# Two steps to an instruction on VectorE in the edge passes of a two-layer graph network

### What does this kernel compute?

```python
# layer 0, over N nodes and 50,000 edges sorted by dst (H = 4 heads, D = 64)
enh = node_features + 0.1 * query_emb[None, :]
Q, K, V = [(enh @ W + b).reshape(N, H, D) for W, b in ((Wq, bq), (Wk, bk), (Wv, bv))]
rel = rel_w[edge_relations]                      # 64 relations
mod_k = K[src] + 0.2 * rel[:, None, :]
scores = jnp.einsum('ehd,ehd->eh', Q[dst], mod_k) / D ** 0.5
seg_max = jax.ops.segment_max(scores, dst, num_segments=N)
ex = jnp.exp(scores - seg_max[dst])
denom = jax.ops.segment_sum(ex, dst, num_segments=N)
w = ex / denom[dst]
agg = jax.ops.segment_sum(w[:, :, None] * V[src], dst, num_segments=N)
...
# layer 1, the same per (dst, edge type): 6 types, keys and values already multiplied by the type's matrices
key_e = k_rel[edge_type, edge_src]
val_e = v_rel[edge_type, edge_src]
att = (q[edge_dst] * key_e).sum(-1) * rel_pri[edge_type] / jnp.sqrt(jnp.float32(dk))
seg = edge_dst * r + edge_type
...
hsum = jax.ops.segment_sum(w[:, :, None] * val_e, seg, num_segments=S)
```

### Which lines change?

Relation add, multiply and reduction work on steps j and j+1 in one instruction where j is even and both belong to the same batch; of the 11 steps of a batch one stays single. The slot of the even step then has none of the three, and the slot of the odd one has them for both. The one-hot of the sums is built for two steps in every second slot, with a ring of four steps in place of three. The query look-ups of an even and an odd step lie in neighbouring banks of one PSUM tensor, and the relation rows of two steps share a bank. In layer 0 the relation one-hot has 64 rows, with three matmuls by the three bfloat16 parts of the relation table, where before a 128-row one covered two parts and a 64-row one the third. Partitions 64 to 127 get half the step data in layer 0. The step data are loaded after the pass's set-up on VectorE. The scores have another layout.

```diff
@@ -120,7 +120,7 @@
-        self.meta = dram("meta", [2, STEPS, 2 * EW], BF)
+        self.meta = dram("meta", [STEPS, 2 * EW], BF)
@@ -554,8 +553,6 @@
-            t.done(nc.vector.tensor_copy(metab[:, :, 2, :], dloc[:, :, :]))
-            t.done(nc.vector.tensor_scalar(metab[:, :, 3, :], EF[:, 2, :, :], float(NREL), None, ALU.add))
@@ -1073,7 +1070,7 @@
-HOTA = 3
+HOTA = 4
@@ -1105,7 +1102,7 @@
-        S = sb("S", [128, 2, 2, H, G], FP)
+        S = sb("S", [128, 2, H, G, 2], FP)
@@ -1116,10 +1113,9 @@
-        relf = sb("relf", [2 * NREL, DK], FP) if layer == 0 else None
-        relp = sb("relp", [2 * NREL, 3, DK], BF) if layer == 0 else None
-        rel = sb("rel", [2 * NREL, DK], BF) if layer == 0 else None
-        psQ = [ctx.enter_context(nc.psum_tensor(f"{L}psQ{s}", [128, 512], FP)) for s in range(2)]
+        relf = sb("relf", [NREL, DK], FP) if layer == 0 else None
+        relp = sb("relp", [NREL, 3, DK], BF) if layer == 0 else None
+        psQ = ctx.enter_context(nc.psum_tensor(L + "psQ", [128, 2, 512], FP))
@@ -1159,11 +1155,21 @@
-        def key_part(j):
-            return kv[:, j % KVRING, :, 0:D]
+        def key_part(j, n):
+            return kv[:, j % KVRING:j % KVRING + n, :, 0:D].rearrange("p s f d -> p (s f) d")
...
+        def relation_part(j, n):
+            at = (j % 2) * 2 * DK
+            return psR[(j // 2) % 2][:, at:at + n * 2 * DK].rearrange("p (f e) -> p f e", e=DK)
+        def in_pair(j):
+            return j % G != 0 if j % 2 else j % G != G - 1
@@ -1181,16 +1187,15 @@
-                for n in range(2):
-                    sp.dma_start(relf[n * NREL:(n + 1) * NREL, :], rel_w).then_inc(rel_loaded, 16)
+                sp.dma_start(relf[:, :], rel_w).then_inc(rel_loaded, 16)
...
-                for a in range(2 if layer == 0 else 1):
-                    rows = slice(a * 64, a * 64 + 64) if layer == 0 else slice(0, 128)
-                    sp.dma_start(meta[rows, p % ring, :, :],
-                                 g.meta[a, 2 * p:2 * p + 2, 0:MW].partition_broadcast(rows.stop - rows.start)) \
+                for a, width in ((0, MW), (1, EW)):
+                    rows = slice(a * 64, a * 64 + 64)
+                    sp.dma_start(meta[rows, p % ring, :, 0:width],
+                                 g.meta[2 * p:2 * p + 2, 0:width].partition_broadcast(64)) \
@@ -1200,6 +1205,7 @@
+            sp.wait_ge(start_ready, 1)
@@ -1268,14 +1274,14 @@
-                if j >= 2:
-                    pe.wait_ge(key_ready, j - 1)
+                if j >= 4:
+                    pe.wait_ge(key_ready, 2 * (j // 2) - 2)
...
-                    out = psR[j % 2][:, f * DK:(f + 1) * DK]
-                    nc.tensor.matmul(out, hot[:, (j // 2) % HOTP, j % 2, cols], rel[:, :], start=True, stop=False)
-                    ins = nc.tensor.matmul(out, hot[0:NREL, (j // 2) % HOTP, j % 2, cols], relp[0:NREL, 2, :],
-                                           start=False, stop=True)
+                    out = relation_part(j, 1)[:, f, :]
+                    for n in range(3):
+                        ins = nc.tensor.matmul(out, hot[0:NREL, (j // 2) % HOTP, j % 2, cols], relp[:, n, :],
+                                               start=(n == 0), stop=(n == 2))
@@ -1298,7 +1304,7 @@
-                                                  S[:, b % 2, f, :, :].rearrange("p h k -> p (h k)"), g.eye(128))
+                                                  S[:, b % 2, :, :, f].rearrange("p h k -> p (h k)"), g.eye(128))
@@ -1318,7 +1324,7 @@
-                    pe.wait_ge(hota_ready, j + 1)
+                    pe.wait_ge(hota_ready, j // 2 + 1)
@@ -1336,14 +1342,13 @@
-                dve.wait_ge(rel_loaded, 32)
+                t.done(nc.vector.memset(meta[64:128, :, :, EW:2 * EW], -1.0))
+                dve.wait_ge(rel_loaded, 16)
...
-                t.done(nc.vector.tensor_copy(rel[0:NREL, :], relp[0:NREL, 0, :]))
-                t.done(nc.vector.tensor_copy(rel[NREL:2 * NREL, :], relp[NREL:2 * NREL, 1, :]))
@@ -1359,34 +1364,37 @@
-                dve.wait_ge(meta_loaded[p % ring], (32 if layer == 0 else 16) * (p // ring + 1))
+                dve.wait_ge(meta_loaded[p % ring], 32 * (p // ring + 1))
...
-            def add_relation(j):
-                keys = by_head(key_part(j))
-                dve.wait_ge(gathered[j % KVRING], 32 * (j // KVRING + 1))
-                dve.wait_ge(relation_ready, j + 1)
-                r = psR[j % 2][:, 0:2 * DK].rearrange("p (f e) -> p f e", f=2)
-                nc.vector.tensor_tensor(keys, keys, r.unsqueeze(2).to_broadcast([128, 2, H, DK]), ALU.add) \
-                    .then_inc(key_ready, 1)
-            def multiply(j):
-                keys = key_part(j)
+            def gathers(j, n):
+                for i in range(j, j + n):
+                    dve.wait_ge(gathered[i % KVRING], 32 * (i // KVRING + 1))
+            def add_relation(j, n):
+                keys = by_head(key_part(j, n))
+                gathers(j, n)
+                dve.wait_ge(relation_ready, 2 * (j // 2) + 2)
+                nc.vector.tensor_tensor(keys, keys, relation_part(j, n).unsqueeze(2).to_broadcast([128, 2 * n, H, DK]),
+                                        ALU.add).then_inc(key_ready, n)
+            def multiply(j, n):
+                keys = key_part(j, n)
...
-                    dve.wait_ge(key_ready, j + 1)
+                    dve.wait_ge(key_ready, j + n)
...
-                    dve.wait_ge(gathered[j % KVRING], 32 * (j // KVRING + 1))
-                dve.wait_ge(query_ready, j + 1)
-                nc.vector.tensor_tensor(keys, keys, psQ[j % 2][:, :].rearrange("p (f d) -> p f d", f=2), ALU.mult) \
-                    .then_inc(prod_ready, 1)
-            def reduce(j):
-                dve.wait_ge(prod_ready, j + 1)
-                nc.vector.reduce_sum(S[:, (j // G) % 2, :, :, j % G], by_head(key_part(j)), axis=AX.X) \
-                    .then_inc(score_ready, 1)
+                    gathers(j, n)
+                dve.wait_ge(query_ready, j + n)
+                nc.vector.tensor_tensor(keys, keys, psQ[:, j % 2:j % 2 + n, :].rearrange("p s (f d) -> p (s f) d", f=2),
+                                        ALU.mult).then_inc(prod_ready, n)
+            def reduce(j, n):
+                dve.wait_ge(prod_ready, j + n)
+                nc.vector.reduce_sum(S[:, (j // G) % 2, :, j % G:j % G + n, :].rearrange("p h k f -> p (k f) h"),
+                                     by_head(key_part(j, n)), axis=AX.X).then_inc(score_ready, n)
@@ -1395,12 +1403,13 @@
-                    dve.wait_ge(sum_ready, j - HOTA + 1)
-                nc.vector.tensor_tensor(hota[:, j % HOTA, :, :],
-                                        g.iota[:, :].unsqueeze(1).to_broadcast([128, 2, PE_ROWS]),
-                                        g.ecol[:, j, :].unsqueeze(2).to_broadcast([128, 2, PE_ROWS]),
-                                        ALU.is_equal).then_inc(hota_ready, 1)
+                    dve.wait_ge(sum_ready, j - HOTA + 2)
+                nc.vector.tensor_tensor(hota[:, j % HOTA:j % HOTA + 2, :, :].rearrange("p s f n -> p (s f) n"),
+                                        g.iota[:, :].unsqueeze(1).to_broadcast([128, 4, PE_ROWS]),
+                                        g.ecol[:, j:j + 2, :].rearrange("p s f -> p (s f)").unsqueeze(2)
+                                        .to_broadcast([128, 4, PE_ROWS]), ALU.is_equal).then_inc(hota_ready, 1)
@@ -1411,9 +1420,9 @@
-                s = S[:, b % 2, :, :, :]
-                nc.vector.tensor_tensor(s, s, g.ncol[:, b * G:(b + 1) * G, :].rearrange("p k f -> p f k")
-                                        .unsqueeze(2).to_broadcast([128, 2, H, G]), ALU.add).then_inc(masked, 1)
+                s = S[:, b % 2, :, :, :].rearrange("p h k f -> p h (k f)")
+                nc.vector.tensor_tensor(s, s, g.ncol[:, b * G:(b + 1) * G, :].rearrange("p k f -> p (k f)")
+                                        .unsqueeze(1).to_broadcast([128, H, 2 * G]), ALU.add).then_inc(masked, 1)
@@ -1472,21 +1481,25 @@
                 if at_slot(k, 0) is not None:
                     one_hot(k)
                 j, w, a = at_slot(k, SCORE), at_slot(k, WEIGH), at_slot(k, ACC)
-                if j is not None and layer == 0:
-                    add_relation(j)
+                n = 0
+                if j is not None:
+                    n = (2 if j % 2 else 0) if in_pair(j) else 1
+                if n and layer == 0:
+                    add_relation(j + 1 - n, n)
                 if w is not None:
                     if w >= DRAIN:
                         weigh_late(w)
-                    hot_sum(w)
-                if j is not None:
-                    multiply(j)
+                    if w % 2 == 0:
+                        hot_sum(w)
+                if n:
+                    multiply(j + 1 - n, n)
                 in_chain(k, 1, max_forward)
                 if a is not None:
                     if a % G == 0:
```

(15 more changed lines are left out.)

### Where does the old version spend its time?

The page is one execution under the profiler, slowest core; times in us unless marked ns, Lnnn a source line. Parts: engine busy times, 40 slices in busy tenths (PEclk is TensorE's granted clock), DMA queues, the critical chain, the costliest instruction groups (busy, mean ns, idle before and its releaser), DMA issues. The chain is left out here.

```text
span 2394.9 us, 34465 instructions
## 1 busy us (share of the span) xinstructions
PE 1553.0 (65%) x7665; PEld 1001.6 (42%) x7665; DVE 1693.3 (71%) x3752; ACT 1230.2 (51%) x4349; POOL 1412.1 (59%) x1526
## 2 busy tenths in 40 slices
PE   0076777777877774222499998057677777673475
PEld 0033455555555553222255554034454444442353
DVE  4654899999999997145433333369889989894465
ACT  0032377887778875011122222029889989892121
POOL 0024777777777762466577775077777777740244
PEclk9998699999999997666699999569999999996687
DMA  3134899999999991441133333389989989852200
GB/s 108 39 129 138 230 216 215 234 214 212 212 222 221 205 216 48 144 116 43 39 122 122 121 122 123 116 241 231 226 231 229 226 222 220 225 135 102 92 22 33
DMA packets 190639, 380.94 MB, mean 159 GB/s; under 512 B 52890, under 2 KB 107766, under 8 KB 187072
## 3 DMA queue, kind: packets, MB, share of 16 engines
q0 software_dynamic: 83936, 233.00, 41.2%
q1 hardware_dynamic: 103384, 142.60, 19.1%
q10 hardware_dynamic: 3130, 3.20, 0.4%
HBM read 310.87 MB, written 68.61 MB: 158 GB/s over the span
## 5 line engine op out<-in xcount | busy, mean ns | idle before, releaser
L1174 POOL DMA_INDIRECT g_kv<-kv,idx x880 | 873.4, 992 | 335.9 <-issue 246.5
L1236 ACT ACTIVATE g_kv<-g_kv,g_W 128x64 f32<-128x64 f32 x3408 | 864.5, 334 | 113.1 <-DVE g_W L1461 103.0
L1328 PE MATMUL g_psA<-g_kv,g_hota 128*127 128x257 f32 x1760 | 498.7, 409 | 63.7 <-DVE g_hota L1400 45.3
L1287 PE MATMUL g_psQ<-Qs,g_hot 125*128 x2640 | 408.7, 293 | 162.7 <-DVE g_kv L1383 118.1
L142 POOL DMA_INDIRECT moved<-word_cols,to_cols x392 | 386.1, 985 | 148.4 <-issue 128.0
L1328 PEld LDWEIGHTS g_psA<-g_kv,g_hota 128*127 128x127 f32 x1760 | 317.7, 201 | 136.7 <-DVE g_hota L1400 74.1
L1287 PEld LDWEIGHTS g_psQ<-Qs,g_hot 125*128 125x128 bf16 x2640 | 240.6, 102 | 289.8 <-issue 233.1
L1383 DVE TENSOR_TENSOR g_kv<-g_kv,g_psQ 128x512 f32<-128x512 f32 x440 | 299.2, 680 | 29.3 <-DMA g_kv<-kv,idx 26.1
L1388 DVE TENSOR_REDUCE g_S<-g_kv 128x8 f32<-128x512 f32 x440 | 299.0, 680 | 1.1
L1409 DVE TENSOR_TENSOR acc<-acc,g_psA 127x257 f32 x440 | 182.7, 415 | 47.1 <-ACT g_ends L1255 34.8
L2101 PE MATMUL t_psM<-t_W,t_hm 128*125 128x384 f32 x600 | 209.6, 500 | 0.0
(11 more groups left out here) (336 smaller groups left out, 1764.7 us busy)
## 6 DMA issues: line engine op xcount, KB each, us to landing
g_meta<-meta SPq DMA_DIRECT2D x330, 128.0 KB
kv<-acc SPq DMA_DIRECT2D x25, 1500.0 KB
g_kv<-kv,idx POOLq DMA_INDIRECT x880
sums<-g_ends SPq DMA_DIRECT2D x440, 2.0 KB
moved<-word_cols,to_cols POOLq DMA_INDIRECT x392
kv<-p_qkv SPq DMA_DIRECT2D x25, 250.0 KB
joint<-y_zero SPq DMA_DIRECT2D x1, 3137.2 KB
X<-in_x_dram ACTq DMA_DIRECT2D x1, 3125.0 KB
```

The costliest lines, as they stand in the source:

```text
L1174: nc.gpsimd.indirect_dma_start(out=kv[:, j % KVRING, f, 0:2 * D], out_offset=None, in_=table[0:rows_in, :], in_offset=bass.IndirectOffsetO ...
L1236: ins = nc.scalar.activation(rows, rows, ACT.Copy, scale=W[:, (j // G) % 2, f, h, j % G:j % G + 1])
L1287: ins = nc.tensor.matmul(psQ[j % 2][:, f * D:(f + 1) * D], hot[0:P, (j // 2) % HOTP, j % 2, f * 128:f * 128 + 128], Q2[:, bass.ds(t * (3 * ...
L1328: ins = nc.tensor.matmul(psA[j % SUMS][0:PE_ROWS, 0:SUMW], hota[:, j % HOTA, f, :], kv[:, j % KVRING, f, D:D + SUMW], start=(f == 0), stop ...
```

### What were the times without the change?

| | before |
|---|---|
| time, median of 3 runs | 2405.79 us (2405.70 to 2405.86) |
| profiled execution, its own time | 2396.69 us |
| profiled execution, span | 2394.9 us |
| TensorE busy | 1553.0 us (65%) |
| VectorE busy | 1693.3 us (71%) |
| ScalarE busy | 1230.2 us (51%) |
| GpSimd busy | 1412.1 us (59%) |
| multiply by the query, L1383, 440 times | 299.2 us |
| reduction to scores, L1388, 440 times | 299.0 us |
| one-hot of the sums, L1400, 440 times | 182.8 us |
| relation add, L1373, 220 times | 149.1 us |

### What did the forecast say?

The prediction took VectorE to bound layer 0's pass, with GpSimd as the next limit. Its terms, 2405.8 - 20 + 3 - 3, gave 2386 us, with 2372 to 2402 us in 8 of 10 cases.

### Did it help?

Change in run time: +2.0%.

The changed kernel takes 2451.65 us (2446.20 to 2460.41, 4 runs) against 2405.74 us before (4 runs now, with one more than in the table above), a ratio of 1.0197 (95% interval 1.0165 to 1.023). On another chip it came to 1.0218 (1.0184 to 1.0252). It is slower by some 46 us where 20 us of gain were forecast.

What follows compares the result with a forecast made beforehand.

Steps and rivals of the forecast that it cites:

- VectorE sets the pace in layer 0's pass: Middle of layer 0's edge pass: VectorE is busy for 118.75 of 120 us and so sets the pace.
- 20.5 instructions of 0.064 us a batch, 26 us in layer 0's pass: Layer 0's pass: pairing removes 20.5 VectorE instructions of 0.064 us a batch, 1.3 us, or 26 us over 20 batches.
- 20 of the 26 us reach the end, since only GpSimd's 2.88 us a step is in the way: Layer 0's pass: VectorE falls to 2.91 us a step, GpSimd needs 2.88 us, so 20 of 26 us count.
- The relation matmuls load TensorE: Layer 0's pass: three relation matmuls add work to TensorE, busy for 96.46 of 120 us; no time was given.
- 3 us for the later step data, a microsecond or so back: Step data load after the pass's set-up, costing 3 us; shorter data and two dropped copies save a microsecond or so.
- 3 us won in layer 1: Layer 1's pass: 20 us of VectorE's time saved, at most 12 us winnable beside GpSimd, 3 us counted.
- The way to the other side: Both passes: query banks freed only at a pair's end make TensorE and VectorE alternate, about 2428 us; chance of slower 0.12.

Runs made afterwards that it cites:

- the relation part alone: Kernel before with 64-partition relation one-hot and three matmuls, shorter step data loaded after the set-up, nothing paired: 2433.86 us, 1.0031 of the kernel before.

### Why was the prediction wrong?

The main cause of the measured outcome, 2451.65 us in place of 2405.74: the multiply of two steps in one instruction frees both query banks in PSUM only when it ends. TensorE then waits up to 4.9 us (0.8 us before) and owes VectorE two look-ups, a sum and relation rows at once, often at the lower clock, and VectorE waits in turn. The number that shows it: with only the pairing put into the kernel before, and the relation part left as it was, the kernel took 2450.8 us, and with a third query bank 2406.4 us, beside 2402.7 us for the kernel before on the same chip.

- **VectorE sets the pace in layer 0's pass.** Right for the kernel before (118.75 of 120 us busy). It didn't stay so: with the change it is busy for 110.90 of 120 us.
- **20.5 instructions of 0.064 us a batch, 26 us in layer 0's pass.** This term was mis-sized. The fixed part of 0.064 us was read from the distances of 0.33 us after 254 elements and 0.60 us after 512, both of operations whose follower doesn't depend on them. The change also removed the one-hot that stood between the relation add and the multiply, and a multiply that starts right behind the add on which it waits starts 1.30 us after it, where an independent follower needs 1.14 us. In slots without softmax work and without a wait, two steps took 5.30 us of VectorE's time before and 5.23 us after, as medians between 335 and 815 us: 0.07 us saved where four instructions made 0.26 us. Over that whole stretch VectorE's busy time per step fell from 475.8 / 157 = 3.03 to 440.5 / 148 = 2.98 us, by 0.05 and not 0.12, and its time not busy rose from 4.2 to 39.5 us. With a third query bank the pairing was level with the kernel before (1.0007, 0.9988 to 1.0026), so not even that 0.05 us reached the end as a gain.
- **20 of the 26 us reach the end, since only GpSimd's 2.88 us a step is in the way.** This is the step that failed. The prediction compared busy times of engines and not the order in which a pair is handed over. With two banks and a pair as the unit there is no second buffer left. Where TensorE's clock was at 1.2 GHz, it needed 606.83 to 611.82 us, 5.0 us, for what lies between two multiplies, and VectorE stood still for 1.41 us. GpSimd never became the limit of the changed kernel; its waits for the sums rose from 32.1 to 60.1 us between 250 and 880 us.
- **The clock** did not occur in the sum. Behind the waits it makes up more than half of the loss: 1,120 extra matmuls that nobody reads, placed where TensorE's longest waits lie, raised the granted clock between 335 and 815 us from 0.90 to 0.96 and took the pairing from 2450.8 to 2424.6 us. The rest, 0.9%, stayed with the clock nearly full, so waits and clock both count. The lower clock alone doesn't make the loss: in the same stretch it was 0.90 in the changed kernel with a third query bank and 0.91 with the relation part alone, and they took 1.0025 and 1.0031 of the kernel before. The filler also occupies TensorE, so the 26 us may understate the clock's share.
- **The relation matmuls load TensorE.** On top of the pairing they cost nothing that shows: the pairing alone took 1.0222 of the kernel before, with the relation part it took 1.0218, on one chip.
- **3 us for the later step data, a microsecond or so back.** Mis-sized. The first one-hot of layer 0's pass came 6.3 us later, and in layer 1 VectorE stood still for 4.95 us in front of its first one-hot until the data had landed. The relation part with this load, and nothing paired, took 1.0031 of the kernel before, some 7 us net.
- **3 us won in layer 1.** Its pass lost 7.1 us. The same hand-over is at least part of it: with the pairing alone its pass took 625.4 us, with the third bank 615.3 us, in the kernel before 610.1 us, one trace each.
- **The way to the other side** was named rightly, TensorE and VectorE taking turns, with 2428 us. It was given a chance of 0.12 only, left out the clock, and put its loss in layer 1's pass (33 us), with layer 0's pass still 13 us faster. Measured were 7.1 us more in layer 1's pass and 30.7 us more in layer 0's.

What stays open: how the loss in layer 1's pass divides, and why its length varied in the two traces of the pairing alone (645.2 and 625.4 us). That the distance of dependent operations eats 0.16 us of a pair's expected gain is read from the timelines; no kernel with the one-hot moved back between them was run. And the remaining 0.07 us a pair, an estimated 7 us in layer 0's pass, didn't show in the time with the third bank either, for a reason that no run settles.

### What carries over to other kernels?

Before two steps are put into one instruction, count the buffers between the engines in units of the new size: two banks are double buffering for single steps and none for pairs. Take the saving per instruction from the start-to-start distance of the operations that will be neighbours afterwards; if one waits for the other, keep something independent between them. And look at what the producer does while it waits: if it is TensorE, the work that it owes after the wait should fit the time that is left at 1.2 GHz too.

### What did the runs show of the hardware?

- Matmuls whose result nobody reads made a kernel faster: with 1,120 of them in TensorE's longest waits the paired kernel took 2424.6 us in place of 2450.8 us, at a granted clock of 0.96 in place of 0.90 between 335 and 815 us.
- A granted clock of 0.90 to 0.91 in that stretch went with 1.021 of the time of the kernel before where VectorE waited 25 us for TensorE in it (the pairing alone), and with 1.0025 to 1.0044 in three kernels where it waited 4 us or less.
- A VectorE operation that waits for the one right ahead of it started 0.13 us (512 elements: 0.72 against 0.59 us) to 0.16 us (1024 elements: 1.30 against 1.14 us) later than one that doesn't. The Trainium skill, "VectorE: DVE Perf Modes", section "The DRAIN you can't avoid", says of its chain of copies that a semaphore after each costs nothing extra. Here every operation signals one, so that alone isn't the difference; what differs is the wait for the direct predecessor, and for that the measured distances decide.
- The fixed part of 0.064 us, from 0.33 us after 254 elements and 0.60 us after 512, fits the Trainium skill, "Perfetto Trace Analysis", section "Optimizing Scalar/DVE Operations", which gives about 60 ns for VectorE on SBUF and advises grouping if the engine is saturated. For PSUM it gives about 125 ns; the multiply reads PSUM, and its distances of 0.60 us (512 elements) and 1.14 us (1024) leave 0.06 us here too. The same section adds that where Scalar and Vector are not saturated but cause bubbles on other engines, breaking up instructions may help. Here VectorE was saturated, with 118.75 of 120 us, and the grouping made the bubbles all the same.
- The kernel before took 2402.7 to 2405.7 us in three of the four sets of runs and 2424.4 us in the other, on another chip. On that chip, with the relation part alone, VectorE waited 16.7 us for step data between 335 and 815 us, up to 3.9 us at a time; in the first trace of the kernel before it was 1.9 us. The two kernels differ, so the chip isn't shown to be the cause of that wait.
